# Chunked delta attention: token products earlier on VectorE, the last rate projections later on TensorE

## Chip, cores and metric

The kernel runs on one core of a Trainium2 chip. The metric is the device time of one execution in microseconds.

## What is computed

Four blocks are computed one after the other on a residual stream of 4 x 1024 tokens of width 256: local attention, a mixture of 8 experts, delta attention, and a feed-forward block with blockwise FP4 rounding. The change is in the third alone. Its core, for each token in order and for each of 16 heads with 64 x 64 states S and R:

```python
kn = k_t / jnp.maximum(norm(k_t), 1e-12)
pred = einsum('bhji,bhj->bhi', S, kn)
r = jnp.clip(v_t - pred, -CLIP, CLIP)
S = a_t[..., None] * S
kp = einsum('bhd,bhde->bhe', kn, S)
S = S + b_t[..., None, None] * kn[..., None] * (v_t - kp)[..., None, :]
o = einsum('bhji,bhj->bhi', S, q_t)
R = aR_t[..., None] * R
kpR = einsum('bhd,bhde->bhe', kn, R)
R = R + g_t[..., None, None] * kn[..., None] * (r - kpR)[..., None, :]
o = o + einsum('bhji,bhj->bhi', R, q_t)
```

Here k, q, v and the decays a = sigmoid(x Wa + ba) and aR are projections of the normalized input; b and g are sigmoid gates.

## The kernel before

`chunked_delta` (L902) works on 32 chunks of 32 tokens for 4 sequences, so that 4 x 32 tokens fill the 128 partitions. The 16 heads are cut into 4 groups of 4. The token recursion inside a chunk becomes a triangular system, whose inverse VectorE makes row by row (`substitute`, 30 steps of two instructions, L1189 and L1190).

A period of the loop deals with three chunks at once. `state` is the work that carries S and R through chunk i. `prepare` makes everything of chunk i+1 that doesn't need the state. `norm` does layer norm and decay rates of chunk i+2. Each engine has its order written out by hand in its own `period(i, par)`; the engines meet only at semaphores (`need(engine, semaphore, count)`). Nothing reorders work: an engine that waits holds up all that stands behind in its list.

The steps that the change and the prediction touch:

- **Rates** of chunk i+2. TensorE `rates` u = 0 to 3 (L1485, 4 matmul instructions of 512 columns each), VectorE `add_bias` (L1133), ScalarE `rate_exp` (L1311), `rate_log` (L1315).
- **Growths.** TensorE `growth` (L1551) cumulates the rates, ScalarE `growth` (L1343, L1344) takes the exponentials into eG and eGn.
- **Token factors** (`products`, L1155 to L1161, VectorE): eG and eGn times keys and queries, in four calls (rec, half), each of 3 or 4 instructions of 128x512. Half 0 goes into FSl and FRl, of which there is one buffer; half 1 into FSh and FRh, of which there are two.
- **Token products** (`gram`, L1571, TensorE, 32 matmuls for rec 0 and 32 for rec 1), for groups in the order 2, 3, 0, 1. VectorE masks and copies each (`gram_out`, L1174). `gram` of groups 0 and 1 need all four calls of `products`.
- **Triangle.** VectorE `triangle_in` (L1180 to L1183), `substitute`, `triangle_out` (L1193, L1195).
- **Turned keys** (TensorE L1594, ScalarE L1348), **values** (L1514, L1331), keys and queries (L1492), result (L1683).
- **State, for each group g.** TensorE `state_rows` (L1604), VectorE `state_rows` (L1200), TensorE `solve(g, 0)` (L1625), `state_predicted` (L1611), `state_outputs` (L1616, L1617), `inner_predicted` (L1632), VectorE `clipped` (L1205 to L1208), TensorE `solve(g, 1)`, `inner_outputs` (L1641), ScalarE `solved` (L1352, L1359), `outputs` (L1364), TensorE `state_update` (L1654) and VectorE `update` (L1213), GpSimd `rescale` (L1052) ahead of the next chunk and `scaled_values` (L1045).

Three banks of PSUM (`unit`, called un) are shared by rates, growths, keys, queries, values, products, turned keys, turned outputs and result. `RATE_BANK`, `OUT_BANK`, `BANKS` and `GRAMS` say which bank each takes, and a `need` ahead of each says whose contents must have been read first.

The trace counts one float32 matmul of the code as two matmul instructions, each with its weight load. So a step over the 16 heads of a group is a row "x32" and 64 instructions of TensorE.

Of the kernel before, what the change touches and what calls it, by code (L numbers as in the profile page):

```python
# [901 lines left out]
def chunked_delta(nc, consts):  # L902
# [14 lines left out]
    with ExitStack() as stack:  # L917
# [21 lines left out]
                 "o_psum o_ready scaled oT_psum oT_ready out_psum out_ready added").split()  # L939
# [3 lines left out]
         o_psum, o_ready, scaled, oT_psum, oT_ready, out_psum, out_ready, added) = [m.sem(n) for n in names]  # L943
# [156 lines left out]
        def _(dve):  # L1100
# [114 lines left out]
            def period(i, par):  # L1215
                state, prepare, norm, put = flags(i)
                n, pn = i + 1, 1 - par
                if state:
                    state_rows(i, 0)
                if norm:  # L1220
                    norm_first(i + 2)
                if prepare:
                    products(n, pn, 0, 1)
                if norm:
                    norm_second(i + 2)
                if state:
# [12 lines left out]
                if prepare:  # L1239
                    products(n, pn, 1, 1)  # L1240
                if norm:
                    add_bias(i + 2, 0)
                if prepare:
                    gram_out(n, pn, 2)
                if state:
                    clipped(i, par, 1)
                    update(i, 1, 0)
                if prepare:
                    products(n, pn, 0, 0)
                    products(n, pn, 1, 0)  # L1250
                if state:
                    state_rows(i, 2)
                    update(i, 1, 1)
                if norm:
                    add_bias(i + 2, 1)
                if prepare:
                    gram_out(n, pn, 3)
                    decays(pn, 0)
                    decays(pn, 1)
                    gram_out(n, pn, 0)  # L1260
                if state:
                    clipped(i, par, 2)
                if prepare:
                    gram_out(n, pn, 1)
                    triangle_in(n, pn)
                if state:
                    update(i, 2, 0)
                if prepare:
                    substitute(1, 6)
                if state:  # L1270
                    state_rows(i, 3)
                    update(i, 2, 1)
                if norm:
                    add_bias(i + 2, 2)
# [26 lines left out]
        def _(act):  # L1301
# [44 lines left out]
            def turned_keys(n, g):  # L1346
                need(act, km_psum, once(n, g))
                nc.scalar.copy(Km[:, g].rearrange("p r j t -> p (r j t)"), un[:, (2, 0, 2, 0)[g]]).then_inc(km_ready, 1)  # L1348
# [27 lines left out]
            def period(i, par):  # L1376
# [24 lines left out]
                if state:  # L1401
                    solved(i, 0, 1)
                if prepare:
                    growth(n, 1, 0)
                if state:
                    outputs(i, 0)
# [6 lines left out]
                if state:  # L1413
                    solved(i, 1, 1)
                    outputs(i, 1)
                if norm:
                    rate_exp(i + 2, 1)
                    rate_log(i + 2, 0)
                if state:
                    solved(i, 2, 0)  # L1420
                    turned_outputs(i, 0)
# [3 lines left out]
                if prepare:  # L1425
                    turned_keys(n, 0)
                if norm:
                    rate_exp(i + 2, 2)
                if state:
                    turned_outputs(i, 2)  # L1430
                    solved(i, 3, 0)
                if prepare:
                    turned_keys(n, 1)
                if norm:
                    rate_exp(i + 2, 3)
                if prepare:
                    values(n, 0)
                if state:
                    solved(i, 3, 1)
                if norm:  # L1440
                    rate_log(i + 2, 1)
# [20 lines left out]
        def _(pe):  # L1462
# [9 lines left out]
            def rates(n, par, u):  # L1472
# [5 lines left out]
                elif u == 2:  # L1478
                    need(pe, gram_done, once(n - 1, 3))
                else:  # L1480
                    need(pe, a_ready, n * 4 + 2)
                    need(pe, km_ready, once(n - 1, 0))
# [20 lines left out]
            def values(n, par, half):  # L1503
                if half == 0:
                    if exists(n + 1):
                        need(pe, a_ready, (n + 1) * 4 + 3)
# [67 lines left out]
            def turned_keys(n, g):  # L1574
                bank = un[:, (2, 0, 2, 0)[g]]
                if g == 0:
                    need(pe, gram_done, once(n, 2))
                    need(pe, oT_ready, once(n - 1, 0))
# [4 lines left out]
                elif g == 1:  # L1583
                    need(pe, gram_done, once(n, 3))
                    need(pe, oT_ready, once(n - 1, 2))
                elif exists(n + 1):
                    need(pe, a_ready, (n + 1) * 4 + 4)
                else:
                    need(pe, km_ready, once(n, 0))
# [23 lines left out]
            def state_outputs(i, par, g):  # L1613
                for b, q_, j in heads:
                    f, hp, rw = feat(q_), g * HJ + j, rows_of(b)
                    mm(po[rw, q_, 1, j], FSof(par, hp)[f, 2, rw], M[f, 0, hp, b, :], start=False, stop=False, skip_group_check=True)  # L1616
                    mm(po[rw, q_, 1, j], FRof(par, hp)[f, 1, rw], M[f, 1, hp, b, :], start=False, stop=False, skip_group_check=True)  # L1617
# [40 lines left out]
            def turned_outputs(i, g):  # L1658
                bank = un[:, OUT_BANK[g]]
                need(pe, o_ready, once(i, g))  # L1660
                if g == 3:
# [4 lines left out]
                    else:  # L1666
                        need(pe, oT_ready, once(i, 2))
                elif g == 2:
                    need(pe, oT_ready, once(i, 1))
                elif exists(i + 1):  # L1670
                    need(pe, gram_done, once(i + 1, 2 + g))
                else:
                    need(pe, *((km_ready, once(i, 2)), (out_ready, i))[g])
# [12 lines left out]
            def period(i, par):  # L1686
# [59 lines left out]
                if state:  # L1746
                    inner_outputs(i, par, 1, 1)
                    state_rows(i, par, 2)
                    state_update(i, 1, 1)
                    state_predicted(i, par, 2)  # L1750
                    solve(i, 2, 0)
                    state_outputs(i, par, 2)
                if prepare:
                    gram(n, pn, 0)
                if state:
                    inner_predicted(i, par, 2)
                if prepare:
                    gram(n, pn, 1)
                if state:
                    state_update(i, 2, 0)  # L1760
                    turned_outputs(i, 0)
                    solve(i, 2, 1)
# [4 lines left out]
                if norm:  # L1767
                    rates(i + 2, par, 2)
                if prepare:
                    turned_keys(n, 0)  # L1770
                if state:
                    state_update(i, 2, 1)
                    state_predicted(i, par, 3)
                    turned_outputs(i, 2)
                    solve(i, 3, 0)
                    state_outputs(i, par, 3)
                if norm:
                    rates(i + 2, par, 3)
                if state:
                    inner_predicted(i, par, 3)  # L1780
                if prepare:
                    turned_keys(n, 1)
                    values(n, pn, 0)
                if state:
                    state_update(i, 3, 0)
                    solve(i, 3, 1)
# [318 lines left out]
```

## Time and profile before

| | us |
|---|---|
| median of 3 runs (lowest to highest) | 3748.35 (3740.09 to 3759.0) |
| the profiled execution, its span | 3744.51, 3742.7 |
| PE busy over the span | 3261.2 (87%) |
| DVE busy | 2564.6 (69%) |
| ACT busy | 1385.1 (37%) |
| POOL busy | 953.9 (25%) |
| delta attention, by its first and last chunk transfers | about 922 to 3344 |

PE is TensorE's matmuls, PEld its weight loads (they overlap), DVE is VectorE, ACT ScalarE, POOL GpSimd. Times in rows are from the start of the span. A row of the timeline gives start, duration, engine, line, operation, what it writes and reads, a count where equal neighbours are merged, and in square brackets how long the engine had been idle before it and who released it. "issue" is a wait for nothing that the profile shows. The end of a matmul is modelled, so rows of neighbours overlap a little.

### The profile page before, as it was taken

Reading aid. Unit: us, or ns where it says so; the run is one execution under the profiler, and the core shown is the slowest. Engines: PE = TensorE matmul, PEld = TensorE weight load, DVE = VectorE, ACT = ScalarE, POOL = GpSimd, SP = SyncE. Lnnn points to the kernel's source line nnn. Section 1 sums busy time; section 2 is a strip of 40 time slices with the busy share of each in tenths; the row PEclk is TensorE's granted clock in tenths of the full one; section 3 lists DMA queues with packets and bytes.
Section 4 is the critical chain, followed back from the end, with each engine's and each line's share of the span. In section 5 each row is a group of like instructions: output and inputs, shape, how many; then the busy total and the mean of one; then the engine's idle time right before and its main releaser. Section 6 shows DMA issues by size and latency. Waiting matters only on the chain. (4 is left out here: it accounts for less than half of the span.)

```text
span 3742.7 us, 141825 instructions
## 1 busy us (share of the span) xinstructions
PE 3261.2 (87%) x62854; PEld 2471.8 (66%) x62854; DVE 2564.6 (69%) x5676; ACT 1385.1 (37%) x3203; POOL 953.9 (25%) x1051
## 2 busy tenths in 40 slices
PE   6774999994889999999899999999999999848888
PEld 4554999993666766666666667666666766635555
DVE  6873111211678888877888888788778878838887
ACT  2221222221344444444444444445444444421111
POOL 2344222221222232222223222222322232211110
PEclk9886999997799999999999999999999999978999
DMA  2116666664000000000000000000000000010000
GB/s 68 51 50 226 188 183 182 188 182 146 7 8 8 7 12 8 7 10 9 8 8 12 8 8 10 9 8 7 10 9 8 7 12 6 5 46 15 23 24 13
DMA packets 98174, 168.17 MB, mean 45 GB/s; under 512 B 15400, under 2 KB 71976, under 8 KB 97312
## 3 DMA queue, kind: packets, MB, share of 16 engines
q1 hardware_dynamic: 76976, 136.07, 11.1%
q0 software_dynamic: 19440, 21.97, 4.2%
q8 instruction: 501, 8.21, 0.9%
q10 hardware_dynamic: 1152, 1.06, 0.1%
q14 instruction: 105, 0.86, 0.1%
HBM read 118.86 MB, written 38.09 MB: 42 GB/s over the span
## 5 line engine op out<-in xcount | busy, mean ns | idle before, releaser
L1052 POOL TENSOR_TENSOR da_M<-da_M,da_decay 128x512 f32<-128x512 f32 x256 | 269.7, 1077 | 738.2 <-DVE da_prev_end L1165 413.2
L1359 ACT COPY da_Ub<-da_U 32x256 f32<-32x256 f32 x1024 | 412.0, 402 | 17.1
L1190 DVE TENSOR_TENSOR da_eGn<-da_eGn,da_z 128x30 f32<-128x30 f32 (+14 forms) x960 | 352.0, 367 | 32.9
L1189 DVE TENSOR_TENSOR da_z<-da_eGn 128x30 f32<-128x30 f32 (+14 forms) x960 | 343.8, 358 | 27.6
L1654 PE MATMUL da_C<-da_Ub,da_Km 128*64 128x256 f32 x2048 | 302.6, 415 | 5.4 <-issue 3.1
L829 PEld LDWEIGHTS le_ps_qkv<-le_scr,le_up 128*128 128x128 f32 x2272 | 265.7, 193 | 4.8 <-ACT le_scr L659 1.8
L829 PE MATMUL le_ps_qkv<-le_scr,le_up 128*128 128x128 f32 x2272 | 267.7, 276 | 1.2 <-ACT le_scr L659 1.2
L1485 PE MATMUL da_unit<-da_wx,da_xnT 128*128 128x512 f32 x512 | 259.1, 630 | 5.1 <-ACT da_xnT L1305 2.2
L1492 PE MATMUL da_unit<-da_xnT,da_wx 128*128 128x128 f32 x2048 | 247.1, 277 | 9.6 <-ACT da_eGn L1344 9.6
L1492 PEld LDWEIGHTS da_unit<-da_xnT,da_wx 128*128 128x128 f32 x2048 | 238.2, 192 | 18.6 <-ACT da_eGn L1344 17.1
L1213 DVE TENSOR_TENSOR da_M<-da_C,da_M 128x512 f32<-128x512 f32 x256 | 176.2, 688 | 72.8 <-PE da_C L1654 68.8
L362 POOL DMA_INDIRECT moe_acc<-le_scr x71 | 110.5, 1556 | 424.8 <-DVE le_scr L560 414.7
L665 ACT ACTIVATE le_scr<-le_ps_qkv 128x512 f32<-128x512 f32 x142 | 84.8, 597 | 361.8 <-PE le_ps_qkv L829 361.8
L1625 PE MATMUL da_A<-da_W,da_TT 32*32 32x64 f32 x8192 | 182.9, 228 | 40.7 <-DVE da_W L1200 22.0
L1625 PEld LDWEIGHTS da_A<-da_W,da_TT 32*32 32x32 f32 x8192 | 137.3, 111 | 113.2 <-issue 49.5
L1654 PEld LDWEIGHTS da_C<-da_Ub,da_Km 128*64 128x64 f32 x2048 | 136.5, 142 | 114.1 <-issue 71.4
L1311 ACT ACTIVATE da_sp<-da_sp 128x512 f32<-128x512 f32 x128 | 80.7, 630 | 327.1 <-DVE da_sp L1133 327.1
L1641 PE MATMUL da_B<-da_U,da_gm 32*32 32x64 f32 x8192 | 175.0, 222 | 17.9 <-ACT da_U L1352 9.7
L1034 POOL TENSOR_TENSOR da_rstd<-da_ve,da_mhalf 128x1 f32<-128x1 f32 x32 | 28.6, 894 | 606.9 <-DVE da_ve L1112 606.9
L1551 PE MATMUL da_unit<-da_cum,da_sp 128*128 128x132 f32 x1024 | 171.5, 322 | 8.3 <-DVE da_ssm L1144 5.7
L560 DVE TENSOR_SCALAR le_scr<-le_ps_oT,le_scr 128x256 f32<-128x256 f32 x36 | 17.4, 483 | 232.1 <-PE le_ps_oT L839 232.1
L1352 ACT COPY da_U<-da_A 128x256 f32<-128x256 f32 x256 | 95.3, 372 | 207.3 <-PE da_A L1625 205.9
(299 smaller groups left out, 7049.8 us busy)
## 6 DMA issues: line engine op xcount, KB each, us to landing
le_up<-in_upT SPq DMA_DIRECT2D x71, 1024.0 KB, 5.1
le_scr<-moe_slots SPq DMA_DIRECT2D x71, 129.0 KB, 4.3
le_down<-in_downT SPq DMA_DIRECT2D x8, 1024.0 KB, 12.3
le_x<-in_x SPq DMA_DIRECT2D x16, 256.0 KB, 4.0
moe_acc<-le_y SPq DMA_DIRECT2D x32, 128.0 KB, 2.3
da_x<-moe_acc SPq DMA_DIRECT2D x128, 32.0 KB, 1.8
stream<-da_xz SPq DMA_DIRECT2D x128, 32.0 KB, 1.6
stream<-da_y POOLq DMA_DIRECT2D x128, 32.0 KB, 2.9
```

The lines of the kernel that those rows point to most:

```text
L829: ins = nc.tensor.matmul(ps_up[j][:, f * P:(f + 1) * P], up[:, n % UB, k, (j * HB + f) * P:(j * HB + f + 1) * P], zsT[:, n % 2, k, :], sta ...
L1052: ins = nc.gpsimd.tensor_tensor(st_, st_, decay[:, par, rec, 2 * g:2 * g + 2].rearrange("p a b -> p (a b)").unsqueeze(2).to_broadcast([P, ...
L1189: c.link(tt(t, Xm[:, s + 1:C, s:s + 1].to_broadcast([P, below, s]), Xm[:, s:s + 1, 0:s].to_broadcast([P, below, s]), ALU.mult))
L1190: c.link(tt(Xm[:, s + 1:C, 0:s], Xm[:, s + 1:C, 0:s], t, ALU.add))
L1213: tt(st_, Cp[:], st_, ALU.add).then_inc((s_updated, r_updated)[rec], 1)
L1359: ins = nc.scalar.copy(Ub[rows_of(b), :, :, b, :], U[rows_of(b), rec])
L1485: ins = mm(bank, xnT[:, par, kk, :], wx[:, kk, u // 2, cols], start=(kk == 0), stop=(kk == KD - 1))
L1492: ins = mm(bank[:, hp * P:(hp + 1) * P], wx[:, kk, j, col:col + P], xnT[:, par, kk, :], start=(kk == 0), stop=(kk == KD - 1))
L1551: ins = mm(bank[:, (hp - h0) * B * PL:(hp - h0 + 1) * B * PL], sp[:, rec, hp * P:(hp + 1) * P], cum[:], start=True, stop=True)
L1625: ins = mm(wu[rw, q_, 2 + rec, j], TT[rw, of_solve(g, q_, rec, j), :], W[rw, rec, q_, j], start=True, stop=True)
L1641: ins = mm(po[rw, q_, 1, j], gm[rw, par, g, q_, (first + j) * C:(first + 1 + j) * C], U[rw, rec, q_, j], start=False, stop=(rec == 1), ski ...
L1654: ins = mm(Cp[feat(q_), j * B * DH:(j + 1) * B * DH], Km[:, g, rec, j, DH * q_:DH * (q_ + 1)], Ub[:, q_, j].rearrange("p b e -> p (b e)"), ...
```

## The change

On VectorE, `products(1, 1)` stands ahead of `state_rows(1)`, `products(0, 0)` ahead of `update(0, 1)`, both earlier than before; `products(1, 0)` stays behind `clipped(1)`, now ahead of `update(1, 0)`. `clipped(2)` moves behind `triangle_in`, `add_bias(2)` ahead of it, `add_bias(3)` ahead of substitution 6, and `clipped(3)` behind substitution 14 where it stood behind 10. On TensorE the products of groups 0 and 1 move ahead of `solve(2, 0)`, rates 2 and 3 come directly behind them and behind the next update; `state_update(0, 1)` goes behind `solve(1, 0)`, `turned_keys(1)` behind `values(0)` and `state_update(3, 0)`. ScalarE's list follows, with `outputs(0)` ahead of `growth(1, 0)` and `rate_log(1)` ahead of `values(0)`. Banks and their waits are dealt out anew. A new semaphore, `rows_read`, tells VectorE that TensorE has read group 1's factors of the chunk before, ahead of writing half 0 anew. No instruction of data is added or removed.

```diff
-        RATE_BANK = (0, 2, 1, 2)
+        RATE_BANK = (0, 2, 0, 1)
-        OUT_BANK = (2, 0, 0, 0)
-        BANKS, GRAMS = ((1, 2), (0, 1), (1, 2), (0, 1)), (2, 3, 0, 1)
+        OUT_BANK = (2, 2, 2, 0)
+        KEY_BANK = (0, 0, 2, 0)
+        BANKS, GRAMS = ((1, 2), (0, 1), (1, 2), (1, 2)), (2, 3, 0, 1)
...
@@ VectorE, products and period
+                if half == 0:
+                    need(dve, rows_read, n)
...
                     gates(n)
+                    products(n, pn, 1, 1)
                 if state:
                     state_rows(i, 1)
+                if prepare:
+                    products(n, pn, 0, 0)
+                if state:
                     update(i, 0, 1)
-                if prepare:
-                    products(n, pn, 1, 1)
...
                     clipped(i, par, 1)
+                if prepare:
+                    products(n, pn, 1, 0)
+                if state:
                     update(i, 1, 0)
-                if prepare:
-                    products(n, pn, 0, 0)
-                    products(n, pn, 1, 0)
-                if state:
-                    state_rows(i, 2)
-                    update(i, 1, 1)
                 if norm:
                     add_bias(i + 2, 1)
                 if prepare:
                     gram_out(n, pn, 3)
                     decays(pn, 0)
                     decays(pn, 1)
+                if state:
+                    state_rows(i, 2)
+                if prepare:
                     gram_out(n, pn, 0)
                 if state:
-                    clipped(i, par, 2)
+                    update(i, 1, 1)
                 if prepare:
                     gram_out(n, pn, 1)
-                    triangle_in(n, pn)
-                if state:
-                    update(i, 2, 0)
-                if prepare:
-                    substitute(1, 6)
-                if state:
-                    state_rows(i, 3)
-                    update(i, 2, 1)
                 if norm:
                     add_bias(i + 2, 2)
                 if prepare:
-                    substitute(6, 11)
-                if state:
-                    clipped(i, par, 3)
+                    triangle_in(n, pn)
+                if state:
+                    clipped(i, par, 2)
+                    update(i, 2, 0)
+                if prepare:
+                    substitute(1, 6)
                 if norm:
                     add_bias(i + 2, 3)
                 if prepare:
-                    substitute(11, 14)
-                if state:
+                    substitute(6, 8)
+                if state:
+                    state_rows(i, 3)
+                if prepare:
+                    substitute(8, 10)
+                if state:
+                    update(i, 2, 1)
+                if prepare:
+                    substitute(10, 15)
+                if state:
+                    clipped(i, par, 3)
                     update(i, 3, 0)
                 if prepare:
-                    substitute(14, 20)
+                    substitute(15, 22)
                 if state:
                     update(i, 3, 1)
                 if prepare:
-                    substitute(20, C - 1)
+                    substitute(22, C - 1)
                     triangle_out(n)
...
@@ TensorE, state_outputs and period
+                if g == 1:
+                    ins.then_inc(rows_read, 1)
...
+                    state_predicted(i, par, 1)
+                    state_outputs(i, par, 1)
+                    solve(i, 1, 0)
                     state_update(i, 0, 1)
-                    state_predicted(i, par, 1)
-                    solve(i, 1, 0)
-                    state_outputs(i, par, 1)
...
                     state_rows(i, par, 2)
+                if prepare:
+                    gram(n, pn, 0)
+                if state:
                     state_update(i, 1, 1)
                     state_predicted(i, par, 2)
+                if prepare:
+                    gram(n, pn, 1)
+                if norm:
+                    rates(i + 2, par, 2)
+                if state:
                     solve(i, 2, 0)
                     state_outputs(i, par, 2)
-                if prepare:
-                    gram(n, pn, 0)
-                if state:
                     inner_predicted(i, par, 2)
-                if prepare:
-                    gram(n, pn, 1)
-                if state:
                     state_update(i, 2, 0)
                     turned_outputs(i, 0)
+                if norm:
+                    rates(i + 2, par, 3)
+                if state:
                     solve(i, 2, 1)
                     inner_outputs(i, par, 2, 0)
                     turned_outputs(i, 1)
                     inner_outputs(i, par, 2, 1)
                     state_rows(i, par, 3)
-                if norm:
-                    rates(i + 2, par, 2)
                 if prepare:
                     turned_keys(n, 0)
...
                     inner_predicted(i, par, 3)
                 if prepare:
+                    values(n, pn, 0)
+                if state:
+                    state_update(i, 3, 0)
+                if prepare:
                     turned_keys(n, 1)
-                    values(n, pn, 0)
-                if state:
-                    state_update(i, 3, 0)
+                if state:
                     solve(i, 3, 1)
...
```

## Rows read from the trace of the kernel before

**Rows 1.** Busy time by engine in one period, then granted clock, DMA share, GB/s.

```profile
2110.91:2183.28 72.37, 66.73 (x1783) 48.51 (x1782) 61.08 (x133) 34.89 (x82) 20.68 (x24) 0.98 0.05 9
```

**Rows 2.** Timeline of TensorE at both ends of this period: queries, first solve, queries.

```profile
2109.07 1.95 PE L1492 MATMUL da_unit<-da_xnT,da_wx 128*128 128x128 f32 x16
2111.35 0.65 PE L1625 MATMUL da_A<-da_W,da_TT 32*32 32x64 f32 x32 [0.33 <-DVE da_W L1200]
...
2181.45 1.95 PE L1492 MATMUL da_unit<-da_xnT,da_wx 128*128 128x128 f32 x16
```

**Rows 3.** Timeline of TensorE, from the solve of group 2 to G.

```profile
2137.79 0.65 PE L1625 MATMUL da_A<-da_W,da_TT 32*32 32x64 f32 x32
...
2141.00 0.56 PE L1571 MATMUL da_unit<-da_FSl,da_KmT 64*32 64x96 f32 x32 [1.58 <-issue]
...
2142.94 0.56 PE L1571 MATMUL da_unit<-da_FSl,da_KmT 64*32 64x96 f32 x31 [0.43 <-DVE da_gm L1174]
2144.86 0.27 PE L1571 MATMUL da_unit<-da_FSl,da_KmT 64*32 64x96 f32 x1 [1.36 <-issue]
2144.86 0.50 PE L1571 MATMUL da_unit<-da_FRl,da_KmT 64*32 64x64 f32 x32
```

**Rows 4.** Timeline of VectorE ahead of G: state rows 1, a product, a copied product.

```profile
2122.32 0.42 DVE L1200 TENSOR_TENSOR da_W<-da_A,da_v 128x256 f32<-128x256 f32 x1 [2.69 <-PE da_A L1604]
...
2132.31 0.68 DVE L1155 TENSOR_TENSOR da_FSl<-da_eG,da_KT 128x512 f32<-128x512 f32 x1
...
2141.97 0.82 DVE L1174 TENSOR_TENSOR da_gm<-da_unit,da_mask 128x640 f32<-128x640 f32 x1 [1.91 <-PE da_unit L1571]
```

**Rows 5.** Timeline of VectorE behind G.

```profile
2145.45 0.82 DVE L1174 TENSOR_TENSOR da_gm<-da_unit,da_mask 128x640 f32<-128x640 f32 x1
...
2154.50 0.69 DVE L1213 TENSOR_TENSOR da_M<-da_C,da_M 128x512 f32<-128x512 f32 x1 [0.84 <-PE da_C L1654]
...
2155.70 0.84 DVE L1189 TENSOR_TENSOR da_z<-da_eGn 128x150 f32<-128x150 f32 x1
...
2160.78 0.42 DVE L1205 TENSOR_TENSOR da_t<-da_v,da_B 128x256 f32<-128x256 f32 x1
...
2162.50 0.68 DVE L1133 TENSOR_TENSOR da_sp<-da_unit,da_ba 128x512 f32<-128x512 f32 x1
2163.09 0.38 DVE L1189 TENSOR_TENSOR da_z<-da_eGn 128x220 f32<-128x220 f32 x1
...
2164.79 0.69 DVE L1189 TENSOR_TENSOR da_z<-da_eGn 128x234 f32<-128x234 f32 x1
...
2176.70 0.32 DVE L1189 TENSOR_TENSOR da_z<-da_eGn 128x150 f32<-128x150 f32 x1
```

**Rows 6.** Timeline of TensorE: the last solve, and group 3's last inner outputs.

```profile
2162.64 0.65 PE L1625 MATMUL da_A<-da_W,da_TT 32*32 32x64 f32 x32
...
2164.64 0.65 PE L1641 MATMUL da_B<-da_U,da_gm 32*32 32x64 f32 x32 [0.32 <-ACT da_U L1352]
```

**Rows 7.** Timeline of ScalarE: a growth of the second decay, outputs of group 0.

```profile
2119.86 0.51 ACT L1344 ACTIVATE da_eGn<-da_unit 128x396 f32<-128x396 f32 x1
...
2123.11 0.38 ACT L1364 COPY da_o<-da_B 128x256 f32<-128x256 f32 x1
```

**Rows 8.** Timeline of TensorE: rates of quarter 0.

```profile
2126.05 1.98 PE L1485 MATMUL da_unit<-da_wx,da_xnT 128*128 128x512 f32 x4
```

**Rows 9.** Timeline of TensorE in the next period: pauses inside state rows and a product.

```profile
2210.21 0.30 PE L1604 MATMUL da_A<-da_M,da_FRh 64*32 64x64 f32 x3 [1.24 <-issue]
...
2218.04 0.31 PE L1571 MATMUL da_unit<-da_FSl,da_KmT 64*32 64x96 f32 x7 [1.36 <-issue]
```

**Rows 10.** DMA queues from 2132 to 2146: packets, MB, share of 16 engines.

```profile
q8 instruction: 3, 0.05, 1.2%
```

**Rows 11.** Timeline of GpSimd behind G: a rescale, scaled values.

```profile
2155.33 2.12 POOL L1052 TENSOR_TENSOR da_M<-da_M,da_decay 128x512 f32<-128x512 f32 x2 [11.14 <-DVE da_M L1213]
...
2164.39 1.57 POOL L1045 TENSOR_TENSOR da_v<-da_v,da_norm 128x256 f32<-128x256 f32 x2 [6.95 <-ACT da_v L1331]
```

More of the change, by code:

```diff
@@ L938, in chunked_delta @@
                  "tt_ready chain pool_chain cleared w_psum w_ready u_psum u_ready ub_ready p_psum wr_ready ds_psum s_updated dr_psum r_updated "
-                 "o_psum o_ready scaled oT_psum oT_ready out_psum out_ready added").split()
+                 "o_psum o_ready scaled rows_read oT_psum oT_ready out_psum out_ready added").split()
         (loaded, x_loaded, var_ready, rstd_ready, z_ready, xz_ready, xz_stored, xn_ready, xT_psum, xT_ready, a_psum, a_ready, sp_ready, k_psum, k_ready, q_psum, q_ready,
@@ L942, in chunked_delta @@
          tt_ready, chain, pool_chain, cleared, w_psum, w_ready, u_psum, u_ready, ub_ready, p_psum, wr_ready, ds_psum, s_updated, dr_psum, r_updated,
-         o_psum, o_ready, scaled, oT_psum, oT_ready, out_psum, out_ready, added) = [m.sem(n) for n in names]
+         o_psum, o_ready, scaled, rows_read, oT_psum, oT_ready, out_psum, out_ready, added) = [m.sem(n) for n in names]
         sq = eG[:, 1, 0:DI].rearrange("p (h t) -> p h t", t=P)
@@ L1246, in period @@
                     clipped(i, par, 1)
-                    update(i, 1, 0)
                 if prepare:
-                    products(n, pn, 0, 0)
                     products(n, pn, 1, 0)
                 if state:
-                    state_rows(i, 2)
-                    update(i, 1, 1)
+                    update(i, 1, 0)
                 if norm:
@@ L1259, in period @@
                     decays(pn, 1)
+                if state:
+                    state_rows(i, 2)
+                if prepare:
                     gram_out(n, pn, 0)
                 if state:
-                    clipped(i, par, 2)
+                    update(i, 1, 1)
                 if prepare:
                     gram_out(n, pn, 1)
+                if norm:
+                    add_bias(i + 2, 2)
+                if prepare:
                     triangle_in(n, pn)
                 if state:
+                    clipped(i, par, 2)
                     update(i, 2, 0)
@@ L1347, in turned_keys @@
                 need(act, km_psum, once(n, g))
-                nc.scalar.copy(Km[:, g].rearrange("p r j t -> p (r j t)"), un[:, (2, 0, 2, 0)[g]]).then_inc(km_ready, 1)
+                nc.scalar.copy(Km[:, g].rearrange("p r j t -> p (r j t)"), un[:, KEY_BANK[g]]).then_inc(km_ready, 1)
             def solved(i, g, rec):
@@ L1402, in period @@
                     solved(i, 0, 1)
+                    outputs(i, 0)
                 if prepare:
                     growth(n, 1, 0)
-                if state:
-                    outputs(i, 0)
                 if norm:
@@ L1420, in period @@
                     solved(i, 2, 0)
+                if norm:
+                    rate_exp(i + 2, 2)
+                if state:
                     turned_outputs(i, 0)
@@ L1436, in period @@
                 if prepare:
+                    turned_keys(n, 0)
+                if state:
+                    solved(i, 3, 0)
+                    turned_outputs(i, 2)
+                if norm:
+                    rate_log(i + 2, 1)
+                if prepare:
                     values(n, 0)
+                    turned_keys(n, 1)
                 if state:
                     solved(i, 3, 1)
-                if norm:
-                    rate_log(i + 2, 1)
                 if prepare:
@@ L1478, in rates @@
                 elif u == 2:
+                    need(pe, a_ready, n * 4 + 1)
+                    need(pe, gram_done, once(n - 1, 1))
+                else:
                     need(pe, gram_done, once(n - 1, 3))
-                else:
-                    need(pe, a_ready, n * 4 + 2)
-                    need(pe, km_ready, once(n - 1, 0))
                 bank, cols = un[:, RATE_BANK[u]], slice((u % 2) * 512, (u % 2 + 1) * 512)
@@ L1505, in values @@
                     if exists(n + 1):
-                        need(pe, a_ready, (n + 1) * 4 + 3)
+                        need(pe, a_ready, (n + 1) * 4 + 4)
                     else:
@@ L1574, in turned_keys @@
             def turned_keys(n, g):
-                bank = un[:, (2, 0, 2, 0)[g]]
+                bank = un[:, KEY_BANK[g]]
                 if g == 0:
-                    need(pe, gram_done, once(n, 2))
-                    need(pe, oT_ready, once(n - 1, 0))
+                    need(pe, gram_done, once(n, 1))
+                    if exists(n + 1):
+                        need(pe, a_ready, (n + 1) * 4 + 3)
                 elif g == 3:
@@ L1583, in turned_keys @@
                 elif g == 1:
+                    need(pe, km_ready, once(n, 0))
+                else:
                     need(pe, gram_done, once(n, 3))
                     need(pe, oT_ready, once(n - 1, 2))
[L1586 to L1589, printed above, removed]
                 need(pe, ds_psum, (n - 1) * NG + g + 1)
@@ L1616, in state_outputs @@
                     mm(po[rw, q_, 1, j], FSof(par, hp)[f, 2, rw], M[f, 0, hp, b, :], start=False, stop=False, skip_group_check=True)
-                    mm(po[rw, q_, 1, j], FRof(par, hp)[f, 1, rw], M[f, 1, hp, b, :], start=False, stop=False, skip_group_check=True)
+                    ins = mm(po[rw, q_, 1, j], FRof(par, hp)[f, 1, rw], M[f, 1, hp, b, :], start=False, stop=False, skip_group_check=True)
+                if g == 1:
+                    ins.then_inc(rows_read, 1)
             def solve(i, g, rec):
@@ L1666, in turned_outputs @@
                     else:
-                        need(pe, oT_ready, once(i, 2))
-                elif g == 2:
-                    need(pe, oT_ready, once(i, 1))
+                        need(pe, out_ready, i)
+                elif g > 0:
+                    need(pe, oT_ready, once(i, g - 1))
                 elif exists(i + 1):
-                    need(pe, gram_done, once(i + 1, 2 + g))
+                    need(pe, gram_done, once(i + 1, 3))
                 else:
-                    need(pe, *((km_ready, once(i, 2)), (out_ready, i))[g])
+                    need(pe, km_ready, once(i, 2))
                 for j in range(HJ):
@@ L1748, in period @@
                     state_rows(i, par, 2)
[L1749 to L1752, printed above, removed]
                 if prepare:
@@ L1755, in period @@
                 if state:
-                    inner_predicted(i, par, 2)
+                    state_update(i, 1, 1)
+                    state_predicted(i, par, 2)
                 if prepare:
                     gram(n, pn, 1)
+                if norm:
+                    rates(i + 2, par, 2)
                 if state:
+                    solve(i, 2, 0)
+                    state_outputs(i, par, 2)
+                    inner_predicted(i, par, 2)
                     state_update(i, 2, 0)
                     turned_outputs(i, 0)
+                if norm:
+                    rates(i + 2, par, 3)
+                if state:
                     solve(i, 2, 1)
@@ L1773, in period @@
                     state_predicted(i, par, 3)
-                    turned_outputs(i, 2)
                     solve(i, 3, 0)
                     state_outputs(i, par, 3)
-                if norm:
-                    rates(i + 2, par, 3)
-                if state:
+                    turned_outputs(i, 2)
                     inner_predicted(i, par, 3)
                 if prepare:
-                    turned_keys(n, 1)
                     values(n, pn, 0)
```

11 lines of the change are left out of this document (2 added, 9 removed).

## The prediction, made before the changed kernel was run

> **What bounds the kernel now.** The page first: the profiled run took 3744.5 us around a span of 3742.7, and is 0.1% below the median of three, 3748.35, so a sum against the profile carries over. The change touches one stage alone, a loop of 32 chunks. No engine stands out in its slices, so I took one period by engine: of 72.4 us VectorE is busy 61 and TensorE 67 [rows 1]. Neither alone explains the period. The list of waits then shows VectorE and TensorE waiting for each other, and the timeline where.
>
> I count from Q, the end of TensorE's second `queries`: 2109.07 + 1.95 = 2111.02. The next Q is 2181.45 + 1.95 = 2183.40 [rows 2]. Every "at" below is trace time minus 2111.02. G is the end of `gram(1)`, the last token product: 2144.86 + 0.50, so at 34.3 [rows 3].
>
> Up to G the two engines hand work back and forth: VectorE waits 2.69 us for the state rows of group 1, ahead of G 1.91 us for a token product [rows 4], and two shorter times between. From G on VectorE is dense but for 0.84 us [rows 5], until `clipped(3)` frees the last solve, which TensorE starts at 2162.64, at 51.6 [rows 6]. From there both engines need 20.8 us to the next Q: TensorE with solve, values, growths, keys and queries, VectorE with substitutions 11 to 30. They meet at the seam, where TensorE waits just 0.33 us for `state_rows` [rows 2]. So the period is three terms, 34.3 + 17.3 + 20.8. A gain in the first counts only if the second, VectorE's list between G and `clipped(3)`, doesn't give it back.
>
> **First term, up to G.** No VectorE product is added; one takes 0.68 us, about 0.6 from start to start [rows 4]. `products(1,1)` goes into the 2.69 us wait: the gates end at 2122.32 - 2.69, at 8.6, ScalarE's factor comes at 2119.86 + 0.51, at 9.35 [rows 4, 7], so three products end near 11.2, when `state_rows(1)` becomes possible (11.3). Hidden.
>
> `products(0,0)` gets a new wait, `rows_read`: it overwrites FSl, which TensorE's `state_outputs(1)` reads. That one stands behind `outputs(0)` of ScalarE, today at 12.1 [rows 7]; moved ahead of `growth(1,0)` it comes near 11.3, and TensorE reads the rows from 11.8 to 13.4. VectorE idles 2 us there. Queued behind the wait are `update(0,1)`, `add_bias(0)`, `gram_out(2)` and `clipped(1)`. Four products, 1 us of slowing beside GpSimd's rescale, 0.6 for the update, 0.6 for the bias, 0.8 for the product's copy: `gram_out(2)` ends near 18.9, against 18.7 now. TensorE needs it for `rates(1)` near 19.4, behind `rates(0)` (1.98 us [rows 8]), `gram(2)`, a prediction and an update. The wait costs nothing; it would from 0.5 us more on.
>
> What leaves the time before G is TensorE's: solve(2,0), `state_outputs(2)` and `inner_predicted(2)`, now behind the last product. They are 128 matmuls; 32 of them take 0.65 us, some less where the next block overlaps [rows 3]: 2.2 us. The 0.43 us wait of `gram(1)` for `gram_out(0)` [rows 3] goes under an update and `state_predicted(2)`. The seam gives 0.3, because VectorE gets slack there (third term). Together 2.9.
>
> Then there are pauses of TensorE that no semaphore explains: 1.58 us ahead of `gram(0)`, and 1.36 us in the middle of `gram(1)`, after 31 of 32 equal matmuls [rows 3]. The next period has 1.24 us at 2210.21 and 1.36 at 2218.04, both inside a group, with roughly two times 256 instructions between them [rows 9]. In this stretch the DMA view has nothing but three transfers of instructions, 0.05 MB [rows 10]. I read the pauses as TensorE outrunning its supply of instructions where it issues small matmuls, each with a weight load. From the end of `rates(1)` to G it issues 1040 instructions; in the new order 784. One pause of 1.5 us falls behind G, where there is slack. G goes from 34.3 to 34.3 - 2.9 - 1.5 = 29.9. With no pause left it is 28.4 (VectorE's `gram_out(0)`, near 27, then sets it); with both kept 31.4.
>
> The Trainium skill, "Runtime: NRT & Kernel Launch", Instruction fetch mechanics, says that blocks of 256 instructions are fetched ahead and that this is hidden, since an engine issues more slowly than blocks arrive. The trace's spacing agrees with the block, its pauses speak against the hiding. By that rule the pauses need not follow the instructions, and rival one or three is as good as the forecast.
>
> **Second term, G to the end of `clipped(3)`.** Now 17.3 us. `rates(2)` stands directly behind `gram(1)`, `add_bias(2)` ahead of the triangle: VectorE waits 1.98 us [rows 8] where it had `gram_out(1)`, 0.82 [rows 5]: +1.1. `clipped(2)` moves behind G: 2162.50 - 2160.78, +1.7. `add_bias(3)` moves ahead of `clipped(3)`: 2163.09 - 2162.50, +0.6. Substitutions 1 to 10 stood before `clipped(3)`, now 1 to 14: two take 2164.79 - 2163.09 = 1.70, four +3.4. The 0.84 us wait for `update(2,1)` goes: -0.8 [rows 5]. GpSimd's rescale of group 2 at 2155.33 slows the VectorE operations beside it (128x150 takes 0.84 us there, 0.32 alone), some 1.2 us; it stays [rows 5, 11]. But GpSimd's scaled values, at 2164.39 behind `clipped(3)` today [rows 11], will fall ahead of it: +0.5. Sum +6.5, less 0.1 of issue: +6.4. TensorE, dense in this term today, gets 2.2 us more work in 23.7 us, so it isn't the bound.
>
> **Third term, `clipped(3)` to Q.** TensorE's list stays. Its wait of 0.32 us for ScalarE's copy of U [rows 6] goes, as the values and the exponential ahead of that copy are now early: -0.3. VectorE's rest falls by 3.4 + 0.6 us, so it idles 4 us before Q; nothing is won by it, since the next products need the queries.
>
> **Sum.** -4.4 + 6.4 - 0.3 = +1.7 us per period, for the 30 periods that have all parts +51 us: 3744.5 + 51 = 3795 us. The order brings the products forward by four and a half microseconds, and puts over six of VectorE's other work between them and the last clipping.
>
> **Rivals.**
> - One, no change: the pauses vanish ahead of G, because of the shorter dense stretch. 1.5 less, +0.2 x 30 = +6: 3751 us. For it: their places differ from period to period. Against: 784 instructions still come without a rate between them, and the pause at 2210.21 falls within the first 330 of such a stretch [rows 9]. Chance 0.20.
> - Two, faster: besides, VectorE's chain behind G is no longer slowed beside GpSimd (1.2 + 0.5 back [rows 5, 11]): -1.5 x 30 = -45: 3700 us. It decides from a last solve before 51.3 on. For: overlap is a matter of timing. Against: the rescale waits for `update(2,1)`, so it always meets what VectorE does next. Chance 0.13.
> - Three, slower still: both pauses stay ahead of G, as gram 3, state rows and gram 0 now follow each other. +1.5, so +3.2 x 30 = +96: 3841 us. Chance 0.15.
> - Four, the change doesn't do what it says: `products(1,0)` still stands behind `clipped(1)`, so not every factor is early. It ends near 22.4 and TensorE asks at 24.5, so this costs nothing; 1 us later than I think it is still free. Inside the forecast.
>
> **Numbers.** The forecast has 0.52; its own range, +-0.8 for pauses and +-0.4 for overlap in each period, is 3760 to 3831 us. About 0.5% (19 us, 0.6 per period) is what a measurement of this kernel can tell from no change. Slower by more: nearly all of the 0.52 and the 0.15, 0.65. Within: 0.22. Faster: 0.13. For 8 in 10 the range takes in rival one, part of two, and three: 3725 to 3848 us.
>
> **What would show it.** G near 30 from Q; `rates(2)` right behind it, with VectorE idle 1 us for it; the last solve starting near 53.4; VectorE idle some 4 us ahead of the queries, and TensorE 2 us ahead of that solve. The forecast is wrong if the last solve starts before 52: then the pauses ahead of G and the slowed VectorE operations are the terms to look at.

## The result, and the profile after

| | before | changed | |
|---|---|---|---|
| median of 4 runs, us | 3749.34 | 3872.18 | ratio 1.033, 95% interval 1.030 to 1.036 |
| span of the profiled execution, us | 3742.7 | 3872.1 | +129.4 |
| forecast, us | | 3795 (3725 to 3848) | the time lies above the range |

The change makes the kernel 3.3% slower. The direction was as forecast, and so was the largest term of the sum; the size was over twice the forecast's +51 us, and one cause of it was not in the forecast at all. The page of the changed kernel, busy time by engine over the whole span and the granted clock in 40 slices:

```profile
PE 3276.4 (85%) x62854; PEld 2485.4 (64%) x62854; DVE 2560.2 (66%) x5676; ACT 1397.4 (36%) x3203; POOL 941.9 (24%) x1051
...
PEclk9887999997899999999989989999999999988998
```

The matmuls are the same and VectorE's busy time too, 2560 against 2565 us. So 129 us of waiting came in. The waits of VectorE from 1500 to 3000 of the changed kernel, 19 periods (who waited, for whom: us in total, times, longest):

```profile
DVE da_FSh L1158 <- ACT da_QT L1336: 82.1, 19, 4.4
DVE da_gm L1177 <- PE da_unit L1581: 51.9, 56, 2.8
DVE da_M L1216 <- PE da_C L1665: 42.8, 41, 3.5
DVE da_FSl L1158 <- PE da_B L1626: 39.7, 19, 3.5
```

and of TensorE, same stretch:

```profile
PE da_A L1636 <- DVE da_W L1211: 73.4, 19, 4.1
```

Two waits are new in every period. VectorE stands 4.3 us ahead of the queries (first row), where it used to meet TensorE, and TensorE 3.9 us on the mean (3.0 to 4.1) ahead of the last solve, for `clipped(3)` (last row). Both were in the forecast (4 and 2 us). `triangle_out` now comes every 78.0 us, against 73.6 before, both as means of all 31 distances: +4.3, in sum 134 us, which accounts for the span.

Cut by the three terms of the prediction (queries' end to G, G to the end of `clipped(3)`, from there to the next queries' end), read from the timelines, 21 periods of before and 19 of the changed kernel up to 3000 us:

| us per period | before | changed | difference | forecast |
|---|---|---|---|---|
| to G | 35.3 | 31.9 | -3.4 | -4.4 |
| G to `clipped(3)` | 17.2 | 23.9 | +6.8 | +6.4 |
| `clipped(3)` to the queries' end | 21.0 | 22.3 | +1.3 | -0.3 |
| sum | 73.4 | 78.2 | +4.7 | +1.7 |

(The sums are of unrounded terms. The first and last periods of the loop, which are not among these, were changed by less, so the mean over the whole loop is +4.3.)

The third row holds the surprise. TensorE's list there has the same instructions. Timeline of TensorE in the changed kernel, from the last solve of one period on:

```profile
2703.99 1.08 PE L1636 MATMUL da_A<-da_W,da_TT 32*32 32x64 f32 x32 [4.10 <-DVE da_W L1211]
2704.84 1.07 PE L1652 MATMUL da_B<-da_U,da_gm 32*32 32x64 f32 x32
2705.85 1.11 PE L1603 MATMUL da_unit<-da_ident,da_KmT 128*128 128x128 f32 x4
2706.89 1.08 PE L1652 MATMUL da_B<-da_U,da_gm 32*32 32x64 f32 x32
```

The solve takes 1.08 us where it took 0.65 [rows 6], the inner outputs 1.07 where they took 0.65 [rows 6]. Busy time by stretch around it (PE, PEld, DVE, ACT, POOL, then the granted clock, DMA share, GB/s):

```profile
2699.90:2704.00 4.10, 0.01 (x2) 0.01 (x2) 3.83 (x10) 0.59 (x1) 0.62 (x1) 0.81 0.00 0
2704.00:2706.00 2.00, 2.00 (x65) 1.83 (x66) 1.90 (x5) 0.82 (x3) 0.00 (x0) 0.50 0.03 8
2706.00:2708.00 2.00, 2.00 (x44) 1.50 (x52) 1.83 (x6) 1.75 (x4) 0.00 (x0) 0.50 0.00 0
2708.00:2710.00 2.00, 2.00 (x66) 1.44 (x67) 1.86 (x5) 0.37 (x1) 0.00 (x0) 0.68 0.03 8
2710.00:2712.00 2.00, 2.00 (x11) 0.69 (x9) 0.44 (x2) 0.59 (x1) 0.00 (x0) 1.00 0.00 0
```

TensorE was idle for 4.1 us, and the next work ran at a granted clock of 0.50, which is 1.2 GHz instead of 2.4, until about 2709.3. The share that the clock took, (1 - granted clock) x length, is 2.2 us a period in this term (1.5 to 3.1), and 0.0 in all 21 periods of before.

### The profile page after: what moved, and what is told of

It reads as the page before. It is cut to its first block and busy times, and to the rows that moved or that the text cites. A ratio compares the mean times of both kernels' runs of the same rounds, so it can differ in the third digit from the quotient of the medians.

```text
span 3872.1 us, 141916 instructions
## 1 busy us (share of the span) xinstructions
PE 3276.4 (85%) x62854; PEld 2485.4 (64%) x62854; DVE 2560.2 (66%) x5676; ACT 1397.4 (36%) x3203; POOL 941.9 (24%) x1051
## 5 line engine op out<-in xcount | busy, mean ns | idle before, releaser
L1665 PE MATMUL da_C<-da_Ub,da_Km 128*64 128x256 f32 x2048 | 293.5, 404 | 23.7 <-ACT da_Ub L1368 17.3
L1502 PEld LDWEIGHTS da_unit<-da_xnT,da_wx 128*128 128x128 f32 x2048 | 238.2, 192 | 18.9 <-ACT da_eGn L1353 17.4
L1652 PE MATMUL da_B<-da_U,da_gm 32*32 32x64 f32 x8192 | 187.3, 234 | 4.9 <-issue 4.6
L1035 POOL TENSOR_TENSOR da_rstd<-da_ve,da_mhalf 128x1 f32<-128x1 f32 x32 | 18.2, 570 | 710.9 <-DVE da_ve L1113 710.9
L1561 PE MATMUL da_unit<-da_cum,da_sp 128*128 128x132 f32 x1024 | 162.7, 309 | 13.5 <-DVE da_ssm L1145 10.9
L1652 PEld LDWEIGHTS da_B<-da_U,da_gm 32*32 32x32 f32 x8192 | 149.4, 118 | 29.6 <-issue 21.1
```

Source lines behind the costliest of these rows:

```text
L1502: ins = mm(bank[:, hp * P:(hp + 1) * P], wx[:, kk, j, col:col + P], xnT[:, par, kk, :], start=(kk == 0), stop=(kk == KD - 1))
L1561: ins = mm(bank[:, (hp - h0) * B * PL:(hp - h0 + 1) * B * PL], sp[:, rec, hp * P:(hp + 1) * P], cum[:], start=True, stop=True)
L1652: ins = mm(po[rw, q_, 1, j], gm[rw, par, g, q_, (first + j) * C:(first + 1 + j) * C], U[rw, rec, q_, j], start=False, stop=(rec == 1), ski ...
L1665: ins = mm(Cp[feat(q_), j * B * DH:(j + 1) * B * DH], Km[:, g, rec, j, DH * q_:DH * (q_ + 1)], Ub[:, q_, j].rearrange("p b e -> p (b e)"), ...
```

## Experiments

The three terms of each kernel, in the same way, from the periods between 1440 and 2180 us, 9 or 10 each. "Pauses" is TensorE's idle time with releaser "issue" ahead of G; "clock" is (1 - granted clock) x length in the third term.

| us per period | to G | G to clipped(3) | to queries' end | pauses | clock |
|---|---|---|---|---|---|
| before | 35.0 | 17.3 | 21.0 | 3.8 | 0.0 |
| changed | 32.2 | 24.0 | 22.4 | 3.0 | 2.3 |
| clip_at_10 | 31.9 | 19.5 | 21.2 | 3.3 | 0.0 |
| busy_gap | 32.2 | 23.9 | 20.7 | 3.4 | 0.0 |
| only_late_clip | 34.6 | 20.7 | 22.1 | 3.8 | 2.0 |
| rates_twice | 37.5 | 17.3 | 21.0 | 3.9 | 0.0 |
| rest_inside | 36.4 | 17.1 | 21.0 | 2.3 | 0.0 |
| busy_no_gap | 32.1 | 19.5 | 23.8 | 3.4 | 0.0 |
| rates_first | 32.9 | 18.3 | 21.2 | 2.1 | 0.0 |

**clip_at_10: the one undo that matters.** Four substitutions go back behind the last clipping.

```diff
-                    substitute(10, 15)
+                    substitute(10, 11)
                 if state:
                     clipped(i, par, 3)
                     update(i, 3, 0)
                 if prepare:
-                    substitute(15, 22)
+                    substitute(11, 22)
```

> The changed kernel with clipped(3) back behind substitution 10 (the four steps 11 to 14 go behind update(3,0)); all else as changed. Theory A (VectorE's chain behind the last product sets the last solve, and TensorE's 4.1 us wait ahead of that solve lets its clock fall to 0.50 for some 4 us after it): the chain loses 3.4 us, the wait shrinks under 1 us, the clock stays at 1.00 from the solve to the queries, the stretch from clipped(3) to the end of the queries goes from 22.3 to 20.6 us. The period falls by 5.1 us, 30 periods by about 150 us: 3720 us, below the kernel before. Rival B (chain alone, the slow tail has another cause): only 3.4 us a period: 3770 us. Rival C (TensorE's own list is what sets the last solve): no change, 3872 us.

Measured: 3716.3 us, 0.993 of before (0.990 to 0.996). A holds, with its number; B (3770) and C (3872) fall. The chain gives back 4.5 us, and the third term 1.1. TensorE no longer waits there, its clock stays at 1.00, and VectorE waits 1.0 us at the seam instead of 4.3:

```profile
DVE da_FSh L1158 <- ACT da_QT L1336: 10.8, 11, 2.0
```

(waits of VectorE from 1400 to 2180, 11 periods). The rest of the change is thus a small gain; these four steps, 3.4 us of VectorE work in the wrong place, turn it into the loss.

The chain gives back more than 3.4 us, because the four steps also stretched it over more of GpSimd's work. VectorE and GpSimd in the changed kernel, in the period of the rows above:

```profile
2697.37 1.11 DVE L1192 TENSOR_TENSOR da_z<-da_eGn 128x220 f32<-128x220 f32 x1
2698.51 0.39 DVE L1193 TENSOR_TENSOR da_eGn<-da_eGn,da_z 128x220 f32<-128x220 f32 x1
```

```profile
2696.05 2.18 POOL L1053 TENSOR_TENSOR da_M<-da_M,da_decay 128x512 f32<-128x512 f32 x2 [14.23 <-DVE da_M L1216]
2698.99 1.54 POOL L1046 TENSOR_TENSOR da_v<-da_v,da_norm 128x256 f32<-128x256 f32 x2 [0.75 <-ACT da_v L1340]
```

The same shape took 1.11 us beside the rescale and 0.39 behind it. Between `update(2,1)` and the end of `clipped(3)` this slowing is about 2.0 us a period in the changed kernel and 1.0 in clip_at_10. Both are estimates: the busy time of these instructions less what the same shapes take undisturbed.

**busy_gap: is it the idle TensorE that costs the clock?** The changed kernel with useless work in the gap.

```diff
-                for rec in range(2):
-                    for j in range(HJ):
-                        ins = nc.tensor.transpose(...)
+                for again in range(7 if g == 1 else 1):
+                    for rec in range(2):
+                        for j in range(HJ):
+                            ins = nc.tensor.transpose(...)
```

> The changed kernel, but TensorE makes the transposes of turned_keys(1) seven times instead of once, 3.6 us more work that falls into its wait ahead of the last solve. Theory A (the wait lets the clock fall): the wait shrinks to about 0.5 us, the granted clock behind it stays near 1.00, the stretch from clipped(3) to the queries' end goes from 22.3 to about 20.9, and the kernel gets faster by 1.4 x 30 = 42 us though it does more: 3830 us. Rival (the slow stretch behind the wait comes from something else than the idle TensorE, as GpSimd or ScalarE): 3872 us or a few more.

Measured: 3832.0 us, 1.023 of before (1.019 to 1.026), 40 us faster than the changed kernel, with more work in each period. The solve in one of its periods, and the stretch behind it:

```profile
1668.22 0.65 PE L1637 MATMUL da_A<-da_W,da_TT 32*32 32x64 f32 x32 [1.48 <-DVE da_W L1211]
```

```profile
1669.00:1675.00 6.00, 6.00 (x172) 3.71 (x161) 5.52 (x15) 3.36 (x8) 0.00 (x0) 1.00 0.02 5
```

It takes 0.65 us again at clock 1.00, behind a wait of 1.48 us. The slow stretch is the clock's, and the clock's fall there is caused by the idle TensorE: the chain of VectorE (23.9) is unchanged. At this place waits of 0.1 to 1.5 us left the clock up in all 20 periods, and waits of 3.0 to 4.1 us in the changed kernel let it fall in all 19. The length of one wait is not the whole story, though. In the kernel before, TensorE stood still three times within 6 us, for 1.58, 0.43 and 1.36 us [rows 3], and then ran at 0.50 as well (the stretch behind G, columns as above):

```profile
2146.00:2149.00 3.00, 3.00 (x67) 1.92 (x68) 2.93 (x4) 0.78 (x3) 0.00 (x0) 0.50 0.03 8
```

**only_late_clip: this part alone, on the kernel before.**

```diff
                 if prepare:
                     substitute(6, 11)
-                if state:
-                    clipped(i, par, 3)
-                if norm:
-                    add_bias(i + 2, 3)
-                if prepare:
-                    substitute(11, 14)
+                    substitute(11, 15)
                 if state:
+                    clipped(i, par, 3)
+                if norm:
+                    add_bias(i + 2, 3)
+                if state:
                     update(i, 3, 0)
                 if prepare:
-                    substitute(14, 20)
+                    substitute(15, 20)
```

> The kernel before with one part of the change alone: clipped(3) behind substitution 14 instead of 10, no other order touched. Theory A: +3.4 us for the four steps, +1.5 for the clock that falls in TensorE's new wait of about 3.4 us, -0.3 at the seam where VectorE then has slack: +4.6 us a period, +138 us: 3888 us, as much as the whole change costs. Without the clock's part: +3.1, 3842 us. If TensorE had slack there of its own: 3749.

Measured: 3866.4 us, 1.031 of before: +117 us against +138 expected and +93 without the clock's part. The middle term grows by 3.4 us as counted, the last by 1.1. One part of the change, put into the old order, costs about what the whole change costs.

**busy_no_gap: the control of busy_gap.** The same seven transposes, in clip_at_10.

> The kernel clip_at_10 with the transposes of turned_keys(1) made seven times, the same 3.6 us of extra work as in busy_gap, but here TensorE has no wait at this place. Theory (the extra work helped in busy_gap only because it filled a wait that let the clock fall): all of it is paid, +3.4 us x 30: 3716 + 100 = 3816 us. Rival (the extra work helps for another reason, as a later copy of keys or values): 3716 us or less.

Measured: 3790.6 us, 1.013 of before (1.011 to 1.016), +74 over clip_at_10. The extra work costs here and pays there, so the rival (a helpful delay of some copy) falls. The third term grows by 2.6 us, all of the extra work: in busy_gap it shortened the wait from 4.10 to 1.48, so it is 2.6 us long and not 3.6 as I had written, which also accounts for 74 us instead of 100.

**rates_twice: do the pauses come from instruction supply?** On the kernel before.

```diff
-                for kk in range(KD):
-                    ins = mm(bank, xnT[:, par, kk, :], ...)
+                for again in range(2 if u == 1 else 1):
+                    for kk in range(KD):
+                        ins = mm(bank, xnT[:, par, kk, :], ...)
```

> The kernel before, with the four matmul instructions of rates quarter 1 issued twice: 1.98 us more of TensorE work in 4 instructions, ahead of the stretch with 1040 small instructions. Theory (the pauses are instruction supply, which catches up during large matmuls): the pauses ahead of the last product fall from 3.8 to about 2 us a period, that product ends under 0.7 us later, and the kernel loses at most 20 us: 3750 to 3770. Rival (pauses come from something that doesn't follow the number of instructions): the pauses stay, 2.0 x 30 = +60 us: 3809 us.

Measured: 3794.1 us, 1.012 of before (1.008 to 1.016), +45, with the pauses at 3.9 us, as before. As I had written it, the theory fell: two quiet microseconds ahead of the small instructions buy nothing. I mended it to a fixed stock that is full by then, and asked for a rest inside the stretch.

**rest_inside.**

```diff
+                if k == 2:
+                    for kk in range(KD):
+                        mm(un[:, lo], xnT[:, par, kk, :], wx[:, kk, 1, 0:512], start=(kk == 0), stop=(kk == KD - 1))
                 for rec in range(2):
```

> The kernel before, with four more large matmul instructions (1.98 us) on TensorE directly ahead of the product of group 0, into banks that this product then overwrites: in the middle of the 1040 small instructions, where the pauses lie, not ahead of them as in rates_twice. Theory, mended: a block of 256 instructions takes some 3.8 us to come, and no more than a fixed stock is held ahead, which is full already when the small instructions begin; a large matmul helps only inside. Then one pause goes: 3.8 us of pauses a period fall to about 2.3, and the kernel loses 0 to 20 us: 3750 to 3770. Rival (the pauses don't follow instruction supply at all): they stay at 3.8, +2.0 x 30 = +60 us: 3809 us.

Measured: 3762.9 us, 1.006 of before (1.004 to 1.008), +19 us for 60 us of work. Pauses fall from 3.8 to 2.3. The idle time of TensorE with releaser "issue" ahead of the token products (us in total, times, whole run) for before, rates_twice and rest_inside in turn:

```profile
  issue: 130.0, 117
```

```profile
  issue: 121.6, 115
```

```profile
  issue: 82.4, 109
```

The same work of 1.98 us costs 45 us over the run at one place and 19 us some 10 us further down TensorE's list. That fits a supply of instructions that is outrun, and not pauses at fixed places.

The trace shows the supply itself. Between 1450 and 2993 us of the kernel before, queue q8 (the instruction transfers of [rows 10]) moves 16 KB packets, one for about 255 recorded instructions of TensorE, weight loads included. All 57 of TensorE's "issue" pauses over 0.7 us in this stretch end 1.2 to 1.6 us after such a packet has ended, and so do all 48 in the 19 periods of the changed kernel; by chance about one in ten would, as the packets come some 4 us apart there. Pauses that follow each other ahead of G are 254 or 255 recorded instructions apart, or a multiple of that, and 3.3 to 4.3 us where nothing lies between. So TensorE waits there for its next block of instructions.

**rates_first: the same, as a move.** clip_at_10 with `rates(2)` from behind the last product to between `state_rows(2)` and the third product.

> The kernel clip_at_10 with rates quarter 2 ahead of the product of group 0 instead of behind that of group 1: no work added, one large matmul moved into the middle of the small ones. By the mended theory of instruction supply one pause of 1.5 us goes, and VectorE no longer waits 1.1 us for these rates behind the last product; the product itself ends 0.5 us later. TensorE's list sets the period, so about 1.0 to 1.5 us a period is won: 3716 - 38 = 3678 us. Rival (pauses don't follow supply): the same pauses, same list of TensorE: 3716 us.

Measured: 3706.2 us, 0.9905 of before. Pauses fall to 2.1 us, G comes 1.0 us later for 2.0 us of work moved ahead of it, VectorE's chain is 1.25 us shorter. The gain over clip_at_10 was 10 us, not 38. Both kernels once more, beside each other:

> The same kernel as clip_at_10, in more rounds, to set it beside rates_first on one chip: 3716 us, 0.993 of the kernel before.

> The same kernel as rates_first. The theory of instruction supply has it 10 us or more below clip_at_10: in its first look the pauses ahead of the last product were 2.2 us a period against 3.4, of which VectorE's later product took back a part. 3706 us, 0.990. If the first difference was chance: 3716, as its neighbour.

Measured: 3710.2 us (0.9915, 0.9890 to 0.9940) and 3700.3 us (0.9884, 0.9858 to 0.9909). The same 10 us, but the intervals overlap: likely, not settled. Both beat the kernel before.

**rows_early.** In rates_first, `state_rows(3)`, `update(2,1)` and `clipped(3)` each one substitution earlier.

> rates_first with state_rows(3) behind substitution 6 instead of 7, update(2,1) behind 8 instead of 9, clipped(3) behind 9 instead of 10. TensorE waits 0.8 us a period for state_rows(3), and VectorE's chain to clipped(3) is about as long as TensorE's list there. If both give way: -0.8 x 30 = -24 us, 3682 us. If one of them holds, or the wait only moves to update(2,1): 3706 us.

Measured: 3704.2 us (0.9892, 0.9859 to 0.9924), the same as rates_first. TensorE's waits for VectorE's state rows, the one named among them, did shrink, from 10.2 to 1.9 us over 21 periods, and nothing came of it: they were not what set the period any more.

## Why the prediction was wrong in size

**Right: what bounds.** The split in three terms held, in this and in the other kernels of the table. So did the warning that a gain ahead of G counts only if the chain behind it doesn't give it back.

**Right: the wait on `rows_read`.** Timeline of VectorE in the changed kernel, one period whose queries end at 2649.27: the first of four products, and the copy of the next token product.

```profile
2663.16 1.03 DVE L1158 TENSOR_TENSOR da_FSl<-da_eG,da_KT 128x512 f32<-128x512 f32 x1 [1.62 <-PE da_B L1626]
...
2667.45 0.82 DVE L1177 TENSOR_TENSOR da_gm<-da_unit,da_mask 128x640 f32<-128x640 f32 x1 [0.18 <-PE da_unit L1581]
```

The rows were read 13.9 us from Q (13.4 forecast), the copy ended at 19.0 (18.9), and TensorE started the `rates(1)` that need it at 2668.95, 19.7 from Q (19.4). The wait of 2 us was there (2.1 on the mean of 19 periods, 1.6 here), and TensorE did not wait for what stood behind it.

**Right: the middle term,** +6.8 against +6.4. VectorE waits for the rates behind the last product, 1.09 us as counted (1.1):

```profile
2682.04 0.69 DVE L1134 TENSOR_TENSOR da_sp<-da_unit,da_ba 128x512 f32<-128x512 f32 x1 [1.09 <-PE da_unit L1495]
```

only_late_clip measured the largest entry, four substitutions, at 3.4 us, as in the sum. Most of the 0.4 us on top is the slowing beside GpSimd, put at 1.2 + 0.5 and here about 2.0.

**Wrong: the third term, -0.3 against +1.3,** 1.6 us a period or 48 us, the largest part of the miss. The step that failed is "TensorE's list stays", read as "takes as long". I had named the new wait of TensorE ahead of the last solve, as a sign to look for, and had given it no price. Its price is the clock behind it, shown by busy_gap: with the clock up the third term is 20.6 us over 20 periods, 1.7 less than in the changed kernel and 0.3 less than before, so the forecast's -0.3 was right for the list itself. Its size was off as well, 2 us forecast and 3.9 measured: VectorE's chain was right, TensorE came early.

**Mis-sized: the pauses,** forecast to fall by 1.5 us. They fell from 3.7 to 3.2 us a period over the long stretch (0.6), 3.8 to 3.0 over the short one: over the long one that is 0.9 us or 27 us of the miss. The step from 256 instructions less to "one pause of 1.5 us falls behind G" is too simple: gram 0 now follows gram 3 and the state rows at once, with nothing large between, and rest_inside and rates_first show that the place of the large matmuls counts, as well as the number of small ones. That was rival three in part. The rest of the first term was right: -2.9 forecast, -2.8 left of -3.4 without the pauses. The clock had no part in it over this stretch: ahead of G it took 1.6 us a period in both kernels.

**The sum:** 1.7 forecast, + 1.6 for the clock, + 0.9 for the pauses, + 0.1 for the rest of the first term, + 0.4 in the chain is 4.7 us, as in the table. Counting this for 30 periods gives 141 us, 12 more than the span grew, because the loop's ends gained. Rival three had +3.2 us a period from pauses alone; the time landed beyond it for another reason. Rival two's mechanism (no slowing beside GpSimd) wasn't seen: the chain was as slow as counted or slower. Rival four cost nothing, as said.

## What to carry to other kernels

When an order is changed so that an engine will wait where it was dense, price what the engine does behind the wait too: here 4 us of idle TensorE cost 1.7 us more at half clock. Work that was moved off a chain leaves room, and what fills the room should be chosen by which engine is late next: here the products did come earlier, and the four substitutions put ahead of the last clipping were worth more than all of it. And where small instructions run at the limit of their supply, a large one between them costs less than its own time, here 19 us for 60.

## What the runs showed of the hardware

- Behind TensorE's wait ahead of the last solve (3.9 us on the mean, 3.6 in only_late_clip), the granted clock was 0.50 in every period, for 3.0 to 6.8 us of the third term, 4.4 on the mean; behind 1.5 us (busy_gap) it was 1.00. TensorE had been busy 36 of the 40 us from 2660 to 2700, just ahead of such a wait, at 1.00. Shorter pauses close together went ahead of 0.50 as well (before, 2146 to 2149).
- TensorE's pauses without a releaser end 1.2 to 1.6 us after a 16 KB instruction packet has ended (57 of 57 in before, 48 of 48 in changed), and lie about 255 recorded instructions or a multiple apart. A large matmul shortened them where it stood between the small ones (3.8 us a period to 2.3), not ahead of them (3.9).
- A VectorE operation of 128x220 took 1.11 us beside a GpSimd operation on the state, and 0.39 right behind it.
- The Trainium skill, "TensorE: Matmul & The Clock Gate", in its part on the clock gate, says that TensorE falls to 1.2 GHz when it idles and starts its next work there. The trace agrees, with the granted clock of 0.50 above. The prediction should have had this as a rival.
